# Four-bit layers with the normalisation on ScalarE and 352 unpadded columns; delta matrices inverted column by column

**Profiler page.** One profiled execution on the slowest core, in us unless ns is written; L12 is line 12 of the kernel. 1 busy time (PEld: TensorE's weight loads), 2 busy tenths in 40 slices (PEclk: granted clock), 3 DMA queues, 4 the chain that ended last, 5 costly groups with the idle time before them and its releaser, 6 DMA issues. The chain is left out here.

```text
span 5981.3 us, 117856 instructions
## 1 busy us (share of the span) xinstructions
PE 4490.3 (75%) x44057; PEld 2811.6 (47%) x44057; DVE 4032.7 (67%) x9213; ACT 2353.0 (39%) x4425; POOL 1785.9 (30%) x2265
## 2 busy tenths in 40 slices
PE   4699998596720665674966669999666799888998
PEld 3122222484410554453744434544344577666776
DVE  6688885787977112786879757777698455485553
ACT  3488887202410103442111146666311344323443
POOL 2455552212433000233124334443244111163110
PEclk9699999798865557765987769999877899888999
DMA  1222220001331425100000023222000000000001
GB/s 41 50 51 51 51 51 19 6 1 49 117 94 38 114 77 104 52 32 21 1 1 0 3 51 63 58 53 52 1 0 0 20 0 0 1 1 1 0 0 29
DMA packets 229468, 203.06 MB, mean 34 GB/s; under 512 B 24067, under 2 KB 202879, under 8 KB 228399
## 3 DMA queue, kind: packets, MB, share of 16 engines
q1 hardware_dynamic: 229039, 197.19, 14.2%
HBM read 118.89 MB, written 72.88 MB: 32 GB/s over the span
## 5 line engine op out<-in xcount | busy, mean ns | idle before, releaser
L534 DVE TENSOR_REDUCE rotary_maxima<-rotary_ps_s 128x1 f32<-128x512 f32 x1024 | 644.3, 684 | 120.1 <-PE rotary_ps_s L697 118.2
L534 DVE TENSOR_REDUCE alibi_maxima<-alibi_ps_s 128x1 f32<-128x128 f32 (+3 forms) x1024 | 451.8, 485 | 233.0 <-PE alibi_ps_s L705 226.3
L782 ACT ACTIVATE rotary_probs<-rotary_ps_s 128x512 f32<-128x512 f32 x1024 | 552.5, 596 | 130.6 <-PE rotary_ps_s L721 128.1
L2161 DVE SCALAR_TENSOR_TENSOR x<-moe_ps_out,moe_weights,x 128x128 f32 (+1 forms) x1024 | 285.6, 344 | 458.2 <-PE moe_ps_out L2202 430.5
L2202 PEld LDWEIGHTS moe_ps_out<-w_moe_w,moe_hidden 128*128 128x128 f32 x4096 | 495.0, 192 | 108.2 <-issue 80.4
L2202 PE MATMUL moe_ps_out<-w_moe_w,moe_hidden 128*128 128x128 f32 x4096 | 500.6, 275 | 0.0
L2189 PE MATMUL moe_ps_hidden<-moe_z,w_moe_w 128*128 128x512 f32 x1024 | 488.7, 600 | 0.0
L2251 ACT ACTIVATE moe_hidden<-moe_ps_hidden,w_moe_b 128x512 f32<-128x512 f32 x512 | 345.6, 687 | 360.2 <-PE moe_ps_hidden L2189 348.4
L782 ACT ACTIVATE alibi_probs<-alibi_ps_s 128x512 f32<-128x512 f32 (+3 forms) x1024 | 394.4, 440 | 214.4 <-PE alibi_ps_s L729 211.3
L697 PE MATMUL rotary_ps_s<-rotary_k_stack,rotary_q_stack 64*128 64x512 bf16 x1024 | 251.2, 404 | 49.6 <-DMA rotary_k_stack<-rotary_parts 25.0
L217 POOL TENSOR_TENSOR moe_rstd<-moe_meanvar,eps 128x4 f32<-128x4 f32 x64 | 12.8, 201 | 907.7 <-DVE moe_meanvar L190 907.7
(11 more groups left out here) (488 smaller groups left out, 10715.2 us busy)
## 6 DMA issues: line engine op xcount, KB each, us to landing
rotary_parts<-rotary_part SPq DMA_DIRECT2D x96, 128.0 KB, 2.2
rotary_q_stack<-rotary_parts SPq DMA_DIRECT2D x192, 64.0 KB
rotary_k_stack<-rotary_parts SPq DMA_DIRECT2D x192, 64.0 KB
convolve_bands<-in_filters SPq DMA_DIRECT2D x192, 64.0 KB, 2.6
alibi_parts<-alibi_part SPq DMA_DIRECT2D x96, 128.0 KB, 2.4
alibi_q_stack<-alibi_parts SPq DMA_DIRECT2D x192, 64.0 KB
alibi_k_stack<-alibi_parts SPq DMA_DIRECT2D x192, 64.0 KB
delta_n<-convolved SPq DMA_DIRECT2D x16, 256.0 KB, 2.0
```

Source lines behind the costliest of these rows:

```text
L534: v.tensor_reduce(maxima[:, blk, 2 * pair + two:2 * pair + two + 1], ps_s1[(j - 1 + u) % 3][:, 0:keys_of(blk)], AXIS.X, ALU.max).then_inc( ...
L782: nc.scalar.activation(probs[u % 8][:, 0:T - lo], ps_s2[(j - 2 + u) % 3][:, 0:T - lo], ACT.Exp).then_inc(s.exp_made, 1)
L2161: v.scalar_tensor_tensor(xb, ps_out[e % 2][:, b:b + 1, :], weights[par][:, b, e:e + 1], xb, ALU.mult, ALU.add).then_inc(s.added, 1)
```

**Starting point.**

| | us |
|---|---|
| median of 3 runs | 5998.68 (5989.8 to 6001.67) |
| profiled execution, its own time | 5983.12 |
| its span, first to last instruction | 5981.3 |
| DVE busy | 4032.7 (67%) |
| PE busy | 4490.3 (75%) |
| POOL busy | 1785.9 (30%) |
| the two four-bit layers, 3047 to 3432 and 4255 to 4639 | 385 and 384 |
| inversion loop, 1742.87 to 1912.93 | 170.1 |

**Computes.**

```python
def fp4_quant_dequant(x):            # groups of 16 along the last axis
    scale = max(|group|) / 6         # at least 1e-12
    return GRID[searchsorted(MID, |x / scale|)] * sign(x) * scale
h = silu(fp4_linear(n, w_gate)) * fp4_linear(n, w_up)      # 128 -> 352
x = x + 0.5 * fp4_linear(h, w_down)                        # 352 -> 128
```

```python
A   = where(tril_strict, kb @ k.T, 0)                      # 32 x 32
inv = solve_triangular(eye + A, eye, lower=True)
```

**Change tried.** Four-bit layer: the normalisation leaves DVE. POOL gets two small instructions behind the inverse root (`shifts`: mean times rstd, then its negative), placed ahead of `finish_hidden` in its list. ACT gets four `activation` with `Identity`, scale rstd and bias shift, between its SiLU of blocks 0, 1 and of blocks 2, 3. DVE runs the quantisation directly, behind a wait for ACT's four instructions. The hidden values lose their padding: 352 columns a block and 1408 elements in the quantisation; the third transpose and the third part of the down product use 96 rows.

Inversion: A is stored transposed (operands of the product swapped, mask turned). Step c takes column c of every row found so far, multiplies it with column c of A below the diagonal into an outer product of (c+1) x (31-c) per matrix, and subtracts that from the columns behind. DVE does both instructions for 6 matrices, POOL both for 2; the two engines wait only for themselves.

```diff
-    POOLED = 3
+    POOLED = 2
-        return eng.tensor_tensor(tmp[:, chunks, 0:i, 0:i], inv[:, 0:i, chunks, 0:i].rearrange("p j n k -> p n j k"),
-                                 a[:, i, chunks, 0:i].unsqueeze(2).broadcast_to([U, n, i, i]), ALU.mult)
-    def sum_up(i, chunks):
-        return nc.vector.tensor_reduce(inv[:, 0:i, chunks, i].rearrange("p j n -> p n j"), tmp[:, chunks, 0:i, 0:i],
-                                       AXIS.X, ALU.add, negate=True)
+    def product_of(c, chunks, t):
+        rows, below, n = c + 1, LAST - c, chunks.stop - chunks.start
+        return t[:, 0:rows * n * below].rearrange("p (j n i) -> p j n i", j=rows, n=n)
+    def multiply(e, c, chunks, t):
+        rows, below, n = c + 1, LAST - c, chunks.stop - chunks.start
+        return e.tensor_tensor(product_of(c, chunks, t), inv[:, 0:rows, chunks, c].unsqueeze(3).broadcast_to([U, rows, n, below]),
+                               a[:, c, chunks, c + 1:].unsqueeze(1).broadcast_to([U, rows, n, below]), ALU.mult)
+    def subtract(e, c, chunks, t):
+        left = inv[:, 0:c + 1, chunks, c + 1:]
+        return e.tensor_tensor(left, left, product_of(c, chunks, t), ALU.subtract)
...
+            for c in range(LAST):
+                at_least(dve, s.updates, c)
+                multiply(nc.vector, c, own, tmp[0]).then_inc(s.products, 1)
+                dve.wait_ge(s.products, c + 1)
+                subtract(nc.vector, c, own, tmp[0]).then_inc(s.updates, 1)
...
     def quantise_n(dve, i, par):
+        dve.wait_ge(norm.s.centred, i * BLK + BLK)
...
-    hq = Quantiser(ph, "h", BLK * F_PAD // GROUP)
+    hq = Quantiser(ph, "h", BLK * F // GROUP)
+    rows = [min(P, F - t * P) for t in range(F_TILES)]
...
-                (0, on(dve, norm.dve_normalise)), (2, lambda i, par: hidden_values(i, par, (2, 3))),
+                (0, on(dve, quantise_n)), (2, lambda i, par: hidden_values(i, par, (2, 3))),
...
-            pipelined(pool, k.seqs, [(0, on(pool, norm.pool)), (3, finish_hidden), (0, finish_n)])
+            def shifts(i, par):
+                pool.wait_ge(norm.s.rstd_made, i + 1)
+                nc.gpsimd.tensor_tensor(shift[:, par, :], norm.mv[:, par, :, 0], norm.rstd[:, par, :], ALU.mult).then_inc(s.shift_steps, 1)
+                pool.wait_ge(s.shift_steps, i + 1)
+                nc.gpsimd.tensor_tensor(shift[:, par, :], k.zero[:].broadcast_to([P, BLK]), shift[:, par, :], ALU.subtract).then_inc(s.shift_made, 1)
+            pipelined(pool, k.seqs, [(0, on(pool, norm.pool)), (0, shifts), (3, finish_hidden), (0, finish_n)])
...
+            def normalise(i, par):
+                act.wait_ge(s.shift_made, i + 1)
+                at_least(act, norm.s.transposed, i - 1)
+                for b in range(BLK):
+                    nc.scalar.activation(norm.n[par][:, b:b + 1, :], x[:, bass.ds(i * BLK + b, 1), :], ACT.Identity,
+                                         bias=shift[:, par, b:b + 1], scale=norm.rstd[:, par, b:b + 1]).then_inc(norm.s.centred, 1)
...
-            pipelined(act, k.seqs, [(2, gate), (3, copy_hidden), (1, on(act, norm.act))])
+            pipelined(act, k.seqs, [(2, lambda i, par: gate(i, par, (0, 1))), (0, normalise), (2, lambda i, par: gate(i, par, (2, 3))),
+                                    (3, copy_hidden), (1, on(act, norm.act))])
```

More of the change, by code:

```diff
@@ L1253, in chunk_products @@
                 mm(ps_v[:], k.reverse[:], v_tm[:], start=True, stop=True).then_inc(s.v_turned, 1)
-                for to, left, right in ((ps_a, out["kbT"][par], kT[par]), (ps_at, kT[par], out["qT"][par])):
+                for to, left, right in ((ps_a, kT[par], out["kbT"][par]), (ps_at, kT[par], out["qT"][par])):
                     for n in range(CHUNKS):
@@ L1321, in delta_inverse @@
     ph = Phase(nc, "delta_inverse", spare)
-    s = ph.signals("loaded zeroed ones products sums pool_products pool_sums stored")
+    s = ph.signals("loaded zeroed ones products updates pool_products pool_updates stored")
     U = seqs * GH * 2
     HALF = CHUNKS // 2
-    POOLED = 3
+    POOLED = 2
+    LAST = CHUNK - 1
     a = ph.sb("a", [U, CHUNK, HALF, CHUNK])
     inv = ph.sb("inv", [U, CHUNK, HALF, CHUNK])
-    tmp = ph.sb("tmp", [U, HALF, CHUNK - 1, CHUNK - 1])
+    own, pooled = slice(0, HALF - POOLED), slice(HALF - POOLED, HALF)
+    tmp = [ph.sb(f"tmp{n}", [U, (HALF - POOLED, POOLED)[n] * CHUNK * CHUNK // 4]) for n in range(2)]
     def dma_rows(eng, sem, sb, dram, load):
@@ L1369, in _ @@
             pool.wait_ge(s.loaded, 16 * 2 * GH)
-            for i in range(1, CHUNK):
-                at_least(pool, s.pool_sums, i - 1)
-                multiply(nc.gpsimd, i, pooled).then_inc(s.pool_products, 1)
+            for c in range(LAST):
+                at_least(pool, s.pool_updates, c)
+                multiply(nc.gpsimd, c, pooled, tmp[1]).then_inc(s.pool_products, 1)
+                pool.wait_ge(s.pool_products, c + 1)
+                subtract(nc.gpsimd, c, pooled, tmp[1]).then_inc(s.pool_updates, 1)
         @block.vector
@@ L2063, in down @@
                     for b in range(BLK):
-                        last = nc.tensor.transpose(ps_hT[t % 2][:, b * P:(b + 1) * P], hidden[par][:, b, t * P:(t + 1) * P], k.ident[:])
+                        last = nc.tensor.transpose(ps_hT[t % 2][0:rows[t], b * P:(b + 1) * P], hidden[par][:, b, t * P:t * P + rows[t]], k.ident[:])
                     last.then_inc(s.hidden_transposed, 1)
@@ L2077, in _, with gate @@
         def _(act):
-            def gate(i, par):
+            def normalise(i, par):
+                act.wait_ge(s.shift_made, i + 1)
+                at_least(act, norm.s.transposed, i - 1)
                 for b in range(BLK):
+                    nc.scalar.activation(norm.n[par][:, b:b + 1, :], x[:, bass.ds(i * BLK + b, 1), :], ACT.Identity,
+                                         bias=shift[:, par, b:b + 1], scale=norm.rstd[:, par, b:b + 1]).then_inc(norm.s.centred, 1)
+            def gate(i, par, blocks):
+                for b in blocks:
                     n = i * BLK + b
```

25 lines of the change are left out of this document (10 added, 15 removed).

**After the run.** New time over old: 0.9786, so faster.

| | before | after |
|---|---|---|
| median | 5994.24 us (5986.15 to 6001.67, 4 runs) | 5863.98 us (5855.91 to 5869.58, 4 runs) |
| span of the profiled execution | 5981.3 | 5867.6 |
| inversion loop | 170.06 | 114.25 |
| first four-bit layer, first statistics to last sum | 381.99 | 350.09 |
| second four-bit layer | 383.44 | 352.22 |

The ratio to the kernel before, over all runs, is 0.9786, with a 95% interval of 0.9773 to 0.9799; the two medians as they stand give 0.9783. By phases the change takes off 55.8 + 31.9 + 31.2 = 118.9 us. The two spans differ by 113.7 and the medians by 130.3. So some 10 us between two executions can come from there.

The account below looks back on a forecast made before the run. DVE was taken to bound the touched phases, partly held off by POOL. Savings of 53 us (inversion) and 66 (four-bit layers) make 119, so the median falls from 5998.7 to 5880 us, range 5860 to 5922.

Parts of the forecast that it names:

- turns: Inversion: DVE's and POOL's instructions exclude each other, so their times add up; loop 117 us, saving 53 us.
- Rival 2: Inversion: DVE and POOL run side by side, loop 80 us, total 5843 us; chance 3%.
- Rival 4: Inversion: POOL pays for each short row; 6257 us at 0.19 us a row, 5928 at 24 ns; chance 5%.
- Rival 1: Four-bit layer: the quantisation isn't held by POOL and ends at 7.4 instead of 9.9; 65 us more saved, 5815; chance 8%.
- Rival 3: Four-bit layers: PE's chain gets longer than its room, so they keep their period; 5946 us; chance 6%.
- hidden under this wait, with 1.4 us to spare at its dearest: Four-bit round: ACT's four normalising activations cost nothing, lying under DVE's wait for POOL until 7.67 us.
- the dear end of my range: Four-bit round: the latest end forecast for ACT's four activations, 5.0 us, in a range from 3.0 with 3.7 expected.
- 7 us in six: Three last rounds a four-bit layer: shorter hidden steps of DVE and POOL (0.6 and 0.5) save 7 us in six rounds.
- 53 + 66 = 119: Whole kernel: 53 us saved in the inversion and 66 in the four-bit layers, 119 us together.

Follow-up runs that it names:

- the doubled activations: The changed kernel with each of ACT's four normalising instructions executed twice, the first time into a tile nobody reads; 5888.83 us in one execution.
- The padded kernel: The changed kernel with the hidden values padded to 384 columns a block again; 5889.63 us in one execution.
- fillings: Twelve extra PE weight products a sequence, against the kernel with inversion wholly on DVE and gated values of blocks 2, 3 ahead of L1930; 5837.49 us.

**Why the prediction was right, point by point.**

- **Inversion.** Predicted 117 us from turns with 0.05 us fixed for each instruction; measured 114.25. The turns show in the trace and by the share of POOL (103.3, 114.3, 123.8 for none, two and three matrices). By the same elements at the same rates (109.8 us) 0.04 us is left for each of the 124 instructions, near the 0.05 taken from the earlier trace rows. Rival 2, side by side, is out.
- **No price for a short row.** Rival 4 had at most 24 ns a row; the last two steps have rows of two columns and one, and POOL's instructions there take 0.37 to 0.66 us in turn with DVE. Beside the elements' 109.8 us the loop has 4.45 us left for everything else, so 1984 rows can have cost 2.2 ns each at most. The Trainium skill's rule for small reads ("GPSIMD Engine Reference", "Performance pitfalls for Q7 kernels") does not hold for the rows of a `tensor_tensor`: the trace disagrees with the estimate made from it.
- **Four-bit round.** Predicted 23.25 to 20.65 for the first steady round; it is 20.60. POOL's end at 7.61 (predicted 7.67), quantisation's end at 9.81 (9.9), DVE idle for 2.80 ahead of the maximum (2.8). (The end of the old quantisation, 11.90 in the prediction, is 11.86 by its own row; that changes nothing.) Rival 1 is out: L1930 is held, and free of POOL it would have given 2.05 us more. Rival 3 is out for the steady rounds: DVE is idle ahead of the gated values for 0.14 us a round, as before (0.11), and the granted clock, 0.73 before, is 0.80.
- **ACT's price.** 0.48 us an activation, four in 1.65, against 0.45 and 1.8. The step "hidden under this wait, with 1.4 us to spare at its dearest" was wrong: I let only L1928 (after: L1930) wait for POOL's second step and did not ask what happens if the `tensor_scalar` ahead of it misses the gap. By the timeline it begins 0.7 us before POOL's gap, and that is all the room there is. At the dear end of my range, 5.0 us, it would have missed the gap, as it does with the doubled activations, which cost 0.6 us a round.
- **The edges.** First rounds: 9.73 instead of 8.64, 1.1 longer twice and 0.5 the third time, 2.7 us in the first layer where I had 4. Last rounds: the step "7 us in six" did not show. From the last L217 to the first layer's end it was 64.85 us and is 61.96; 2.9 gained where a round of 2.6 and 3.5 more stood. DVE's last sum waits for the last down product, and that took 2.5 us longer. The timeline of the kernel before, and then of the one after:

```profile
3425.86 2.94 PE L2071 MATMUL fp_ps_down<-w_fp_down,fp_hiddenT 128*128 128x128 f32 x24 [0.68 <-ACT fp_hiddenT L2091]
```

```profile
3346.22 5.49 PE L2079 MATMUL fp_ps_down<-w_fp_down,fp_hiddenT 128*128 128x128 f32 x24 [0.67 <-ACT fp_hiddenT L2107]
```

The granted clock is 1.00 in the first and 0.50 in the second. My sum had no term for PE's clock at a layer's end. Ahead of the transposes PE had been idle for 6.69 us before and 8.13 after, but the length of that wait doesn't decide the level by itself. In the kernel without POOL's L1941 the last wait and the transposes are the same in both layers, and the product behind them is not:

```profile
3303.70 2.94 PE L2072 MATMUL fp_ps_hT<-ident,fp_hidden 128*128 128x128 f32 x12 [6.72 <-POOL fp_hidden L2044]
3307.31 5.17 PE L2079 MATMUL fp_ps_down<-w_fp_down,fp_hiddenT 128*128 128x128 f32 x24 [0.67 <-ACT fp_hiddenT L2107]
...
4442.16 2.93 PE L2072 MATMUL fp_ps_hT<-ident,fp_hidden 128*128 128x128 f32 x12 [6.72 <-POOL fp_hidden L2044]
4445.76 2.94 PE L2079 MATMUL fp_ps_down<-w_fp_down,fp_hiddenT 128*128 128x128 f32 x24 [0.67 <-ACT fp_hiddenT L2107]
```

With the inversion wholly on DVE, and the four-bit layers as in the change, the last product took 2.94 us in the first layer and 5.49 in the second, and the stretch from the last L217 59.56 and 63.87 us. With 2.94 on both sides the gain is thus 5.3, near the 6.1 of my sum. The padded kernel had 2.94 in both layers and the changed one 5.49 in both, which makes 5.1 of the 7 us that are missing there. What decides the level at a layer's end, no run shows.
- **Sum.** 53 + 66 = 119 predicted; 55.8 + 63.1 = 118.9 measured. The 3 us too little for the inversion and the 3 too much for the edges cancel, so that the sum is closer than its terms; that is luck. On the medians the forecast was 5880 us; 5863.98 is 16 less, inside the range of 5860 to 5922 and near its lower end. For this difference the rest of the program is wide enough, but no run says what it is.

**What to carry to other kernels.**

Where a DVE instruction of a held form (listed below) meets a GpSimd instruction and both work on on-chip operands, add their times instead of taking the longer one. So ask of each DVE instruction whether it is of such a form before moving it under a GpSimd step or away from one. A held instruction of 0.18 us took 1.73 here, and moving work forward moves small instructions into new meetings. Cover is measured to the first held instruction of a chain, not to its longest.

**What the runs showed of the hardware.**

- Held by POOL's `tensor_tensor`: `tensor_tensor` and `scalar_tensor_tensor` with two on-chip inputs (2.61 for 1.76 us in the inversion, 2.75 for 0.69 in the four-bit layer) and `tensor_scalar`, down to 32 elements a row (1.73 for 0.18). Not held: `tensor_reduce` (0.69 under POOL's step) and `tensor_tensor` with one operand in the accumulators (0.95 for two, against 0.92 without POOL).
- POOL is held by DVE in the same way: 2.26 for 1.06 us beside a `scalar_tensor_tensor` of DVE.
- A gap between two chained POOL instructions of some 0.08 us lets one waiting DVE instruction in.
- PE's clock follows what PE did before, but not its last wait alone. Behind 5.20 us without work a product took 1.54 us at a granted clock of 0.50, behind a filled wait 0.76 at 1.00. With fillings in every round 31 of 32 down products took 2.94 us, and without them 3 of 32 did. Yet in the kernel without POOL's L1941, behind the same wait of 6.72 us, the same product took 5.17 us in one layer and 2.94 in the other.
